# Turning every other gathered tile by a transposing transfer in an attention and mixture-of-experts kernel

### Which function is being tuned?

```python
xn = _layernorm(x, axis=-1)
x = x + _L0_attn_ref(xn, wq, wk, wv, wo) + _L0_ffn_ref(xn, router_w, wg_r, wu_r, wd_r, wg_s, wu_s, wd_s)
# attention: one head of width 1024, rotary q and k, 4096 tokens, softmax(q k / 32) v, then wo
# ffn: 2 shared experts (width 512), and 16 routed experts (width 256), top 2 of each token:
g = einsum('td,edm->tem', flat, wg_r); u = einsum('td,edm->tem', flat, wu_r)
h = silu(g) * u * comb[:, :, None]          # comb: weight of each token's two experts, else 0
out = shared + einsum('tem,emd->td', h, wd_r)
```

### What does the change do?

Of the 79 tiles of gathered rows those with an even number are turned as before. Those with an odd number are turned by a transposing transfer that SyncE issues, straight from the gathered rows to a second buffer of turned rows. The transfer for tile t + 2 stands in SyncE's list behind the gate and up product of tile t. GpSimd waits for this transfer, in place of TensorE's turn, before it gathers new rows over the old. To make room, the probabilities' turned copies (a_pt, the stationary side of the products at L826) have two buffers in place of three. SyncE's list is walked step by step, with the loads of q and of x at their places in it.

```diff
--- before.py
+++ after.py
@@ -788,13 +788,14 @@
         wgu = [ar.take("a_wgu%d" % i, 2 * NCH * MID_R, BF16) for i in range(2)]
         wdb = [ar.take("a_wd%d" % i, 2 * D, BF16) for i in range(2)]
         xg = [ar.take("a_xg%d" % i, D, BF16) for i in range(2)]
-        xgt = ar.take("a_xgt", D, BF16)
+
+        xgt = [ar.take("a_xgt%d" % i, D, BF16) for i in range(2)]
         ta = ar.take("a_t", MID_R, F32)
         hh = ar.take("a_h", MID_R, BF16)
         ht = ar.take("a_ht", MID_R, BF16)
         ys = Area(XV + 8 * 8192, REG)
         yb = [ys.take("a_y%d" % i, D, F32) for i in range(2)]
-        pt = [ar.take("a_pt%d" % i, 512, BF16) for i in range(3)]
+        pt = [ar.take("a_pt%d" % i, 512, BF16) for i in range(2)]
         mx = small[:, 0:8]
         nmx = [small[:, 8 + i:9 + i] for i in range(2)]
         lp = [small[:, 12 + 4 * i:16 + 4 * i] for i in range(2)]
@@ -805,7 +806,7 @@
         s_t, s_te, s_av, s_oe, s_rl = sem(root, "a_t_"), sem(root, "a_te"), sem(root, "a_av"), sem(root, "a_oe"), sem(root, "a_rl")
         s_r1, s_r1e, s_r2, s_th, s_h = sem(root, "a_r1"), sem(root, "a_r1e"), sem(root, "a_r2"), sem(root, "a_th"), sem(root, "a_h_")
         s_r3, s_r3e, s_y, s_ye = sem(root, "a_r3"), sem(root, "a_r3e"), sem(root, "a_y_"), sem(root, "a_ye")
-        s_own2 = sem(root, "a_own")
+        s_own2, s_xt = sem(root, "a_own"), sem(root, "a_xt")
         B0 = 6
         NSTEP = 8 * NTOK + 9
 
@@ -823,7 +824,7 @@
                 for kc in range(4):
                     for h in range(2):
                         o = (4 * (k % 8) + kc) * 1024 + h * 512
-                        mm = pe.matmul(bank(4 + h), pt[k % 3][:, kc * 128:kc * 128 + 128],
+                        mm = pe.matmul(bank(4 + h), pt[k % 2][:, kc * 128:kc * 128 + 128],
                                        xv[:, o:o + 512],
                                        start=(k % 8 == 0 and kc == 0), stop=(k % 8 == 7 and kc == 3))
                 mm.then_inc(s_av, 1)
@@ -875,27 +876,30 @@
                                            wdb[(t - 1) % 2][:, m * D:m * D + 512],
                                            start=(m == 0), stop=(m == 1))
                         mm.then_inc(s_y, 1)
-                    if t < NRT:
-                        pe.wait_ge(s_xg[t % 2], 16 * (t // 2 + 1))
+                    if t < NRT and t % 2 == 0:
+                        pe.wait_ge(s_xg[0], 16 * (t // 2 + 1))
                         for c in range(NCH):
                             mm = pe.matmul(bank16(6)[:, c * 128:c * 128 + 128],
-                                           xg[t % 2][:, c * 128:c * 128 + 128], ident,
+                                           xg[0][:, c * 128:c * 128 + 128], ident,
                                            start=True, stop=True, is_transpose=True)
                         mm.then_inc(s_r1, 1)
                 elif what == 1 and 0 <= t <= NRT:
                     if t < NRT:
                         pe.wait_ge(s_wg[t % 2], 16 * (t // 2 + 1))
-                        pe.wait_ge(s_r1e, t + 1)
+                        if t % 2 == 0:
+                            pe.wait_ge(s_r1e, t // 2 + 1)
+                        else:
+                            pe.wait_ge(s_xt, 16 * (t // 2 + 1))
                         if t >= 1:
                             pe.wait_ge(s_ye, 2 * t - 1)
                         for c in range(NCH):
-                            mm = pe.matmul(bank(7), xgt[:, c * 128:c * 128 + 128],
+                            mm = pe.matmul(bank(7), xgt[t % 2][:, c * 128:c * 128 + 128],
                                            wgu[t % 2][:, c * 512:(c + 1) * 512],
                                            start=(c == 0), stop=(c == NCH - 1))
                         mm.then_inc(s_r2, 1)
                     if t >= 1:
-                        if t < NRT:
-                            pe.wait_ge(s_r1e, t + 1)
+                        if t < NRT and t % 2 == 0:
+                            pe.wait_ge(s_r1e, t // 2 + 1)
                         for m in range(2):
                             mm = pe.matmul(bank(6), ht[:, m * 128:m * 128 + 128],
                                            wdb[(t - 1) % 2][:, m * D + 512:m * D + 1024],
@@ -934,11 +938,11 @@
                         if t >= 3:
                             act.wait_ge(s_acc, 16 * y_done(t - 3))
                         act.copy(yb[(t - 1) % 2][:, 0:512], bank(7)).then_inc(s_ye, 1)
-                    if t < NRT:
-                        act.wait_ge(s_r1, t + 1)
-                        if t >= 1:
-                            act.wait_ge(s_r2, t)
-                        act.copy(xgt[:, :], bank16(6)).then_inc(s_r1e, 1)
+                    if t < NRT and t % 2 == 0:
+                        act.wait_ge(s_r1, t // 2 + 1)
+                        if t >= 2:
+                            act.wait_ge(s_r2, t - 1)
+                        act.copy(xgt[0][:, :], bank16(6)).then_inc(s_r1e, 1)
                 elif what == 1 and 0 <= t <= NRT:
                     if t < NRT:
                         act.wait_ge(s_r2, t + 1)
@@ -986,12 +990,12 @@
                 k = n - 8
                 if 0 <= k < 8 * NTOK:
                     dve.wait_ge(s_t, k + 1)
-                    if k >= 3:
-                        dve.wait_ge(s_av, k - 2)
-                    if k == 2:
+                    if k >= 2:
+                        dve.wait_ge(s_av, k - 1)
+                    if k == 0:
 
                         dve.wait_ge(s_qst, 32 * NI)
-                    dve.tensor_copy(pt[k % 3][:, :], bank16(k % 2)[:, 0:512]).then_inc(s_te, 1)
+                    dve.tensor_copy(pt[k % 2][:, :], bank16(k % 2)[:, 0:512]).then_inc(s_te, 1)
                 if what == 1 and 0 <= t < NRT:
                     dve.wait_ge(s_th, t + 1)
                     own.step(dve.scalar_tensor_tensor(ta[:, :], ta[:, :], 1.0, bank(7)[:, 0:MID_R],
@@ -1068,7 +1072,10 @@
                     gp.dma_start(out_d[i * 128:i * 128 + 128, :], ob[:, :], accum_op=ALU.add
                                  ).then_inc(s_acc, 16)
                 if what == 0 and 0 <= t and t + 2 < NRT:
-                    gp.wait_ge(s_r1, t + 1)
+                    if t % 2 == 0:
+                        gp.wait_ge(s_r1, t // 2 + 1)
+                    else:
+                        gp.wait_ge(s_xt, 16 * (t // 2 + 1))
                     rows(t + 2)
                 if what == 1 and 0 <= t <= NRT:
                     if t + 2 < NRT:
@@ -1092,13 +1099,27 @@
             sp.wait_ge(s_qst, 32 * NI)
             sp.dma_start(qb[1][:, :], q_d[1]).then_inc(s_q[1], 16)
             sp.dma_start(ob[:, :], x_d[0:128, :]).then_inc(s_x, 16)
-            for i in range(NTOK):
-                if i + 2 < NTOK:
+
+            def turned(t):
+
+                sp.wait_ge(s_xg[1], 16 * (t // 2 + 1))
+                if t >= 3:
+                    sp.wait_ge(s_r2, t - 1)
+                sp.dma_start_transpose(xgt[1][:, :].rearrange("p (c r) -> p c r", c=NCH), xg[1][:, :]
+                                       ).then_inc(s_xt, 16)
+
+            turned(1)
+            for n in range(NSTEP):
+                i, s = n // 8, n % 8
+                t, what = stage(n)
+                if what == 1 and t % 2 == 1 and t + 2 < NRT:
+                    turned(t + 2)
+                if s == 7 and i + 2 < NTOK:
                     sp.wait_ge(s_qk, 8 * (i + 1))
                     sp.dma_start(qb[i % 2][:, :], q_d[i + 2]).then_inc(s_q[i % 2], 16)
-                if i >= 1:
-                    sp.wait_ge(s_acc, 16 * o_done(i - 1))
-                    sp.dma_start(ob[:, :], x_d[i * 128:i * 128 + 128, :]).then_inc(s_x, 16)
+                if s == 1 and 2 <= i <= NTOK:
+                    sp.wait_ge(s_acc, 16 * o_done(i - 2))
+                    sp.dma_start(ob[:, :], x_d[(i - 1) * 128:i * 128, :]).then_inc(s_x, 16)
 
         return ((tensor_p, tensor_a), (vector_p, vector_a), (scalar_p, scalar_a), (sync_p, sync_a),
                 (gpsimd_p, gpsimd_a)), tables
```

### What does the profiler show before the change?

One profiled execution on the slowest core, in us unless ns is written; L12 is line 12 of the kernel. 1 busy time (PEld: TensorE's weight loads), 2 busy tenths in 40 slices (PEclk: granted clock), 3 DMA queues, 4 the chain that ended last, 5 costly groups with the idle time before them and its releaser, 6 DMA issues.

```text
span 1963.6 us, 30948 instructions; the slowest of 8 cores (1948.0 to 1963.6 us)
## 1 busy us (share of the span) xinstructions
PE 1900.6 (97%) x10270; PEld 925.2 (47%) x10474; DVE 847.9 (43%) x1779; ACT 502.3 (26%) x812; POOL 519.1 (26%) x541
## 2 busy tenths in 40 slices
PE   4999999999999999999999999999999999999997
PEld 2444444444444444444545454454545454544543
DVE  3434444547777775333333333333333333333332
ACT  4333223211111112223223222322322332232220
POOL 3111001012222101333333333333333333333310
PEclk9999999999999999999999999999999999999999
DMA  9779536544334336767767876788878686675442
GB/s 185 151 180 196 153 97 135 118 131 113 93 101 108 97 99 139 125 124 138 141 126 134 160 137 128 136 160 144 153 137 150 119 160 130 118 149 101 77 70 44
DMA packets 143080, 253.14 MB, mean 129 GB/s; under 512 B 79280, under 2 KB 79568, under 8 KB 138800
## 3 DMA queue, kind: packets, MB, share of 16 engines
q0 software_dynamic: 55472, 145.04, 44.7%
q1 hardware_dynamic: 87456, 106.12, 19.0%
HBM read 367.08 MB, written 92.68 MB: 234 GB/s over the span
## 4 chain that ended last, share of the span: by engine, by line
PE 76%; DMA 12%; DVE 7%; issue 2%; SPq 1%; POOL 0%; ACT 0%; DVEq 0%; ACTq 0%; POOLq 0%
PE pall L826 22%; PE pall L856 21%; DMA q_rows<-p_qst 8%; PE pall L892 7%; PE pall L303 6%; PE pall L320 6%; PE pall L307 5%; PE pall L837 3%; DVE p_rot L746 2%; DVE p_rot L742 2%; PE pall L881 2%; PE pall L900 2%; PE pall L874 2%; PE pall L287 1%; DVE p_qst L744 1%
## 5 line engine op out<-in xcount | busy, mean ns | idle before, releaser
L826 PE MATMUL pall<-xvS,a_pt 128*128 128x512 bf16 x2011 | 479.2, 379 | 4.4 <-DVE a_pt L994 1.9
L965 DVE TENSOR_SCALAR_CACHE_REDUCE a_sc<-pall 128x512 f32<-128x512 f32 x256 | 177.0, 692 | 337.3 <-PE pall L856 282.9
L826 PEld LDWEIGHTS pall<-xvS,a_pt 128*128 128x128 bf16 x2048 | 199.3, 98 | 244.7 <-issue 7.3
L856 PE MATMUL pall<-kallS,a_q 128*128 128x512 bf16 x998 | 239.2, 381 | 1.3
L856 PE MATMUL pall<-kallS,q_first 128*128 128x512 bf16 x1000 | 237.5, 380 | 1.9 <-DVE a_sc L965 0.7
L994 DVE COPY a_pt<-pall 128x512 bf16<-128x512 bf16 x256 | 108.4, 424 | 255.4 <-PE pall L837 255.4
L1081 POOL DMA_INDIRECT out<-a_y,tablS x79 | 127.9, 1619 | 149.8 <-DMA out<-a_o 70.3
L936 ACT COPY a_y<-pall 128x512 f32<-128x512 f32 x79 | 46.2, 585 | 467.3 <-PE pall L874 373.4
L921 ACT ACTIVATE a_pr<-a_sc,smallS 128x1024 bf16<-128x1024 f32 x128 | 145.9, 1143 | 60.2 <-DVE smallS L971 60.2
L892 PE MATMUL pall<-a_wgu,a_xgt 128*128 128x512 bf16 x601 | 145.6, 381 | 4.8 <-DMA a_wgu<-wgu,widxS 3.3
L1031 POOL DMA_INDIRECT a_xg<-xn_rows,tablS x79 | 78.1, 988 | 258.7 <-PE pall L881 149.6
(11 more groups left out here) (128 smaller groups left out, 1910.0 us busy)
## 6 DMA issues: line engine op xcount, KB each, us to landing
p_tab<-tab SPq DMA_DIRECT2D x32, 768.0 KB, 5.0
s_x<-x SPq DMA_DIRECT2D x32, 512.0 KB, 7.8
out<-s_dst SPq DMA_DIRECT2D x64, 256.0 KB, 4.6
a_o<-x SPq DMA_DIRECT2D x32, 512.0 KB, 4.5
out<-a_o POOLq DMA_DIRECT2D x32, 512.0 KB, 6.1
xn_rows<-s_xr SPq DMA_DIRECT2D x32, 256.0 KB, 5.8
q_rows<-p_qst SPq DMA_DIRECT2D x64, 128.0 KB, 4.8
q_first<-q_rows SPq DMA_DIRECT2D x16, 256.0 KB, 3.6
```

The costliest lines, as they stand in the source:

```text
L826: mm = pe.matmul(bank(4 + h), pt[k % 3][:, kc * 128:kc * 128 + 128], xv[:, o:o + 512], start=(k % 8 == 0 and kc == 0), stop=(k % 8 == 7 an ...
L856: mm = pe.matmul(bank(2 + n % 2), qb[i % 2][:, c * 128:c * 128 + 128], kall[:, o:o + 512], start=(c == 0), stop=(c == NCH - 1))
L965: dve.tensor_scalar(sc[:, s * 512:(s + 1) * 512], bank(2 + n % 2), SCALE, None, ALU.mult, ALU.max, accum_out=mx[:, s:s + 1]).then_inc(s_se, 1)
```

### How fast was the old version?

| | |
|---|---|
| time, three runs | 1971.61, 2320.22, 2348.59 us (median 2320.22) |
| profiled execution, its own time | 1965.29 us |
| its span on the slowest core (all cores) | 1963.6 us (1948.0 to 1963.6) |
| TensorE busy (matmul) | 1900.6 us, 97% |
| VectorE / ScalarE / GpSimd busy | 847.9 (43%) / 502.3 (26%) / 519.1 us (26%) |
| granted TensorE clock, mean | 0.995 to 0.997 of full on each core |
| chain that ended last | TensorE 76%, transfers 12%, VectorE 7% |

### What did the forecast say?

The prediction took TensorE to set the pace in the last stage, about 1,000 us. Turns saved, -17.6 us, plus 1.6 us for later weights gave -16 us from 1971.6 us: 1955.6, predicted as 1956 us, range 1944 to 1978 us.

### What happened to the run time?

New time over old: 1.0057, so slower.

The changed kernel took 1985.86 us in the median of 20 executions (1969.12 at the lowest); the kernel before, in 20 executions beside it, 1970.22 us. The ratio is 1.0057 with a 95% interval of 1.0034 to 1.0080: slower by 0.6%, about 11 us. The medians hold some executions in which the cores of one die ran at a lower clock; the ratio leaves those out, and so is not the quotient of the medians.

The account below looks back on a forecast made before the run.

Parts of the forecast that it names:

- The gain on TensorE: Last stage, TensorE: turns of 39 of 79 routed tiles vanish, 0.45 us each, 17.6 us, all on the critical path.
- 6.1 and 7.1 from medians: Odd routed tiles: a gather lands in 6.1 us, a turning transfer 7.1 us after issue, 13.2 us in series.
- I allow 1 or 2 us in all for weights that land a little later: Last stage, transfer engines 0.6 to 0.8 busy: they bear one more 256 KB transfer every 28 us, costing 1 or 2 us.
- whether the new transfer itself lands in time: Last stage: gather and turn, 13.2 us, fit nearly two tile periods, 28.4 us, even with SyncE held some 10 us.
- The rival that the prediction named: Last stage: turning transfers stretch to 25 us or more, TensorE waits 78 us, ending about 2032 us; over 2% slower, chance 0.10.
- the large form: Last stage: TensorE waits 2 us at each of 39 odd tiles, ending at about 2032 us; over 2% slower, chance 0.10.
- two buffers of turned probabilities in place of three cost nothing: TensorE's order: the product that frees a buffer stands ahead of the next turn, so two buffers cost nothing.
- the copies taken from ScalarE give nothing: Last stage, ScalarE: 39 copies of 1.02 us go, 40 us in sum, but off the path, so no gain.

### Why was the prediction wrong?

The prediction was 1956 us, 0.8% faster, in a range of 1944 to 1978 us. The changed kernel was slower by 0.6% (ratio 1.0057, interval 1.0034 to 1.0080; median 1985.86 us).

**The main cause: the 39 turning transfers slow the transfers beside them, and TensorE waits for weights.** With all of TensorE's and ScalarE's turns kept and the 39 transfers only added, writing to a buffer that nothing reads, the kernel took 1.0095 of before (1.0073 to 1.0117), 18.7 us more, and TensorE waited 11.1 us in the mean of the cores for down weights, against 0.8 us before and 11.4 us in the change. With the change kept but all turning transfers except the first cut to 32 KB of plain copy, it took 0.9963 of before (0.9949 to 0.9977), 7.3 us less, and waited 1.1 us. Cost and gain add up to +11.4 us; the change measured +11.2, closer than the intervals of 3 to 5 us to each side can show.

**The gain on TensorE was right as a term.** 39 turns of 0.45 us, 17.6 us in all, were read from the distance between a turn and the next product; after the change two undisturbed tiles take 27.9 us in place of 28.4.

**But 17.6 us was too much as a sum.** The prediction allowed no start-up cost. At the start of the stage the first odd tile has no lead of two tile periods: its gather took 13.4 us and its turning transfer 14.7 us one behind the other, as the chain of waits of the slowest core shows, where the prediction had added 6.1 and 7.1 from medians. The rows, from the slowest core after (start, us, what):

```profile
765.31 13.39 DMA a_xg<-xn_rows,tablS
...
778.76 14.65 DMA a_xgt<-a_xg
...
793.66 2.84 PE pall L896 x8
```

TensorE waited 4.2 us for it in the mean. Even with the later transfers cut to 32 KB, the last stage was only 10.5 us shorter on the four cores 4 to 7 (1176.0 to 1165.5), not 17.6.

**The step that failed: "I allow 1 or 2 us in all for weights that land a little later".** This term of the sum measured +10.6 us of waiting for down weights in the mean of the cores, and about +5.7 us, over all waits, of products at half clock behind them: in one case 4.79 us of standing was followed by a granted clock of 0.50 (1.2 GHz) and eight products in 3.41 us in place of 1.73, and a stretch that begins 7.5 us after the standing ended shows a granted clock of 1.00 again. The Trainium skill, in "TensorE: Matmul & The Clock Gate", the part on the HAM clock gate, says that an idle TensorE falls to 1.2 GHz and goes back to 2.4 GHz when it has been busy; the trace agrees.

The reasoning asked whether the new transfer itself lands in time, and in steady state it did. It should have asked what the transfer does to those already there, and which of them has the least slack. That was readable before the change. GpSimd's additions to the output form a serial chain, each waiting for the landing of the one before, and its list holds the down weights directly behind an addition. Before the change TensorE came for down weights, at the earliest, 10.1 us after their issue, and those it waited for (seven, 0.8 us a core) had taken up to 13.8 us: there was no slack left in the worst tiles. After it, an addition issued 0.33 us before a turning transfer kept GpSimd from the next one for 22.2 us, and the down weights behind it took 22.7 us.

**The rival that the prediction named was the one that came, at a fifth of its price.** It had TensorE stand 2 us at each of 39 odd tiles, 78 us. All waits together rose by 16.0 us in the mean of the cores, at a few tiles (seven on the slowest core for down weights) and for another operand than the turned rows. The prediction gave the large form, slower by over 2%, a chance of 0.10, and for the small one its range reached only to 1978 us, 0.3% slower than the 1971.6 it counted from.

**The other sizing error: the metric is the slowest of eight cores.** Rare long waits fall now on one core and now on another: in the first four executions of the change the slowest core was 6, 1, 7 and 4. The mean of the spans rose by 9.8 us in the profiled executions, the slowest by 19.9.

**What is and isn't shown of the mechanism.** Bytes and pieces are not enough. Plain copies of the same 256 KB in place of the turning ones took 0.9973 (rows of 2 KB), 0.9995 (256-byte pieces; 0.9948 to 1.0043) and 0.9982 (128-byte pieces; 0.9970 to 0.9994) of before, with 2.7, 2.5 and 4.0 us of waiting for down weights. The last took 13.3% of the transfer engines' time on SyncE's queue, the turning transfers 14.5%, with 11.4 us of waiting. So part of the cost is load and part goes with the transposing kind; how much each is stays open. That the kind has a part of its own, the records of single packets show: over 910 us of the last stage on the eight cores, no packet took longer than 3.3 us before or with any of the plain transfers, where 82 did in the change, up to 10.4 us, and 80 with the turning transfers added beside the old turns, up to 11.4 us, every one while packets of a turning transfer were in progress. In one such stretch of 5 us the engines moved 14 GB/s in place of 150. So at times nearly all transfer engines stand at once while a turning transfer is under way. Why, why only at some tiles, and what else makes up the 22 us of the addition, stays open.

The Trainium skill says in "Advanced Engine Details and Errata", section "X-Bar Transpose (TRN2)", that "TRN2 transpose DMAs are as fast as regular DMAs". The engines' time here speaks against it: SyncE's queue rose by 7.6 points with the turning transfers and by 2.5 with plain rows of the same size.

Down weights issued late and down weights served late both occur: of the 91 us of waits on the eight cores, 35 and 46 us. With the down weights issued ahead of the addition, none was late any more and 2.0 us of waits in the mean were left in place of 11.4, all for weights that took over 13.8 us; but TensorE's waits for turned rows rose from 4.2 to 8.8 us, and what the kernel's time gained isn't known, as too few of its executions can be compared.

**The rest:** the prediction had two buffers of turned probabilities in place of three cost nothing (its "turned weights"). In the kernel with the small transfers, which has the two buffers, TensorE waited 1.9 us for them on each of the cores 4 to 7, as before the change, and with 128-byte pieces 1.9 us on all eight. In the change the wait was 3.4 us in the mean against 2.2 before, nearly all of the rise on core 1; whether that is the buffers' was not tried. That the copies taken from ScalarE give nothing was not tried by itself. The wait of GpSimd for the turning transfer was not the cost: it came to 16.2 us in the mean of the cores in the change, and to 18.0 us with plain pieces of 128 bytes, where TensorE waited 4.0 us for down weights.

### What carries over to other kernels?

Before moving 17 us from a saturated engine to the transfer engines, look at how busy they are in that stage (0.74 here, 0.83 after) and find the transfer with the least time between issue and use; that one pays, not the new one. A serial chain of accumulating transfers in a list that also issues weights passes on each stretched landing. Look at the longest packets and not only at the engines' busy share: the share rose from 0.81 to 0.83 between plain pieces and turning transfers, and the longest packet from 3.2 to 10.4 us. Price a rare wait with the clock lost behind it and on the slowest core, not the mean, and count the first tile of a pipelined hand-over separately.

### What did the hardware show that was not expected?

While a turning transfer was under way, the transfer engines at times nearly stood still: groups of packets that started together took 3.4 to 11.4 us each, 15 of 8 KB and 5.2 us in one case, where the mean of that size is 0.83 us. From 940 to 1850 us, on the eight cores, not one packet over 3.3 us was seen without a turning transfer in progress.

A turning transfer of 256 KB from SBUF to SBUF took about 34 us of engine time, 2.2 us of all sixteen: 7.6 points of SyncE's queue, times 16 engines and 910 us, over 32 transfers. Worked out in the same way, plain rows of 2 KB took 11 us, pieces of 256 bytes 19 us, and pieces of 128 bytes 29 us of engine time. Additions beside turning transfers had a tail that the plain transfers didn't give them: over the eight cores, the longest time from the issue of a tile's addition to what GpSimd could issue behind it was 15.6 us before and with 128-byte pieces, 22.2 us in the change, and 22.5 us with the turning transfers added.
